# Adapters' output products as two 64-row tiles on two banks, with side work laid out anew

## The edit

`adapter` now works on one part at a time. The masked input has half the columns: 64 rows (8 sequences) of a group stand in one tile, the other 64 rows in the other, and each tile is multiplied with its own 64 rows of `b2T` or `a1T` onto 128 columns (8 sequences) of a bank. The two tiles of a pair write to the two banks of the two halves m; in part 1 the banks are exchanged. Both halves are complete after part 1. The mask holds 8 sequences for each half of the partitions, and one VectorE instruction of 256 columns masks both groups. The u of a block goes to a gate bank in place of `mlp[1]`. The side work of TensorE, ScalarE and VectorE is put on other steps, and some f32r products are cut in two halves of the columns. Before the loop the adapters' products of the first two blocks take the same form.

```diff
@@ -62,7 +63,7 @@
         ident = sb("ident", [P, P])
-        mask = sb("mask", [P, NQ, QB])
+        mask = sb("mask", [P, NQ // 2, QB])
         wT = sb("wT", [P, 2 * C, D])
         wh_rest = sb("wh_rest", [P, C, D])
         wh_part = sb("wh_part", [P, 2, C, D], F16)
...
@@ -105,8 +106,8 @@
         xT = sb("xT", [P, 2, C, TOK])
-        u_sb = sb("u_sb", [P, G, TB, NQ, QB])
-        v_sb = sb("v_sb", [P, G, TB, NQ, QB])
+        u_sb = sb("u_sb", [P, G, TB, NQ // 2, QB])
+        v_sb = sb("v_sb", [P, G, TB, NQ // 2, QB])
         hid = sb("hid", [P, C, TOK])
         hid_hi, hid_lo = (sb(f"hid_{w}", [P, C, TOK], F32R) for w in ("hi", "lo"))
         z_hi, z_lo = (sb(f"z_{w}", [P, C, TOK], F32R) for w in ("hi", "lo"))
...
@@ -281,12 +285,13 @@
                 if g == G - 1:
                     mm.then_inc(made, 1)
-            def project_x(n, g, bnk=mlp[1], c0=0):
+            def project_x(n, g, bnk=None, c0=0):
                 if g == 0:
                     pe.wait_ge(x_landed[n % 2], 16 * (n // 2 + 1))
-                    if bnk is mlp[1]:
-                        pe.wait_ge(z_made, 4 * (n - 1) + 2)
-                project(2, xT[:, n % 2, :, :], g, u_made, bnk, c0)
+                    wait(pe, gate_out, 2 * TB * (n - 2))
+                project(2, xT[:, n % 2, :, :], g, u_made, pre_gate[(n - 1) % 2][1] if bnk is None else bnk, c0)
             def project_hid(n, g, bnk=None):
...
@@ -303,10 +308,7 @@
             def down_base(n, m, k, banks=mlp):
                 if k == 0 and banks is mlp and n > 0:
-                    if m == 0:
-                        pe.wait_ge(z_made, 4 * n)
-                    else:
-                        pe.wait_ge(u_masked, 2 * (n + 1))
+                    pe.wait_ge(z_made, 4 * n - 2 * m)
                 product(banks[m][:, :], down, xT[:, n % 2, k, :], m, k, start=(k == 0))
             def up_base_f32(m, k):
...
@@ -325,30 +327,42 @@
                         pe.wait_ge(hid_hi_made, 4 * (n - 1) + 2 * (max(k, m) + 1))
                     if part == "hl":
                         pe.wait_ge(hid_lo_made, 4 * (n - 1) + 2 * (k + 1))
-                    parts_product(mlp[m][:, :], up_hi, up_lo, hid_hi[:, k, :], hid_lo[:, k, :], m, k, part,
+                    cols = slice(0, TOK) if half is None else half_of(half)
+                    parts_product(mlp[m][:, cols], up_hi, up_lo, hid_hi[:, k, cols], hid_lo[:, k, cols], m, k, part,
                                   start=(k == 0 and part == "hh"))
-            def adapter(rows, bank, src, m, groups, made):
-                for g in groups:
-                    mm = pe.matmul(by_batch(bank[:, :])[:, :, g * BG:(g + 1) * BG], rows[:, g, m * P:(m + 1) * P],
-                                   src[:, g, :, :, :].rearrange("p s j b -> p s (j b)"), start=False,
-                                   stop=(g == G - 1), skip_group_check=True)
-                if G - 1 in groups:
-                    mm.then_inc(made, 1)
-            def down_adapter(n, m, groups=(0, 1), banks=mlp):
-                pe.wait_ge(u_masked, 2 * (n + 1))
-                adapter(b2T, banks[m], u_sb, m, groups, mid_made)
-            def up_adapter(n, m, groups=(0, 1)):
-                pe.wait_ge(v_masked, 2 * n + groups[-1] + 1)
-                adapter(a1T, mlp[m], v_sb, m, groups, mlp_made)
+            def adapter(n, rows, banks, src, part, begun, made):
+                if part == 1:
+                    pe.wait_ge(begun, 2 * (n + 1))
+                for g in range(G):
+                    for i in range(2):
+                        m = (i + part) % 2
+                        b0 = g * BG + i * BG // 2
+                        mm = pe.matmul(by_batch(banks[m][:, :])[:, :, b0:b0 + BG // 2],
+                                       rows[i * HP:(i + 1) * HP, g, m * P:(m + 1) * P],
+                                       src[i * HP:(i + 1) * HP, g, :, :, :].rearrange("p s j b -> p s (j b)"),
+                                       start=False, stop=(g == G - 1 and part == 1), skip_group_check=True,
+                                       tile_position=(i * HP, 0))
+                        if g == G - 1:
+                            mm.then_inc(begun if part == 0 else made, 1)
+            def down_adapter(n, part, banks=mlp):
+                pe.wait_ge(u_masked, n + 1)
+                adapter(n, b2T, banks, u_sb, part, mid_begun, mid_made)
+            def up_adapter(n, part):
+                pe.wait_ge(v_masked, n + 1)
+                adapter(n, a1T, mlp, v_sb, part, mlp_begun, mlp_made)
             def gate_bias(n, m, start):
-                if start:
+                if start and n > 0:
                     wait(pe, gate_out, 2 * TB * (n - 1))
+                    pe.wait_ge(v_masked, n + 1)
                 pe.matmul(pre_gate[n % 2][m][:, :], b_part[:, m * P:(m + 1) * P], ones_bf[:, :],
                           start=start, stop=False, skip_group_check=True)
...
@@ -359,16 +373,19 @@
                                zp[:, 0, k, half * SH:(half + 1) * SH, :, 1].rearrange("p s b -> p (s b)"),
                                m, k, stop=stop)
-            def gate_z(n, m, k, part):
+            def gate_z(n, m, k, part, half=None):
                 made = z_lo_made if part == "hl" else z_hi_made
-                first = part == "hh" and k == 1 and m == 0
+                first = part == "hh" and k == 1 and m == 1
                 if first:
-                    pe.wait_ge(v_masked, 2 * (n + 1))
+                    wait(pe, gate_out, 2 * TB * (n - 1))
+                    if n < LAST:
+                        pe.wait_ge(u_masked, n + 2)
                 pe.wait_ge(made, 4 * (n - 1) + 2 * (2 - k))
-                parts_product(pre_gate[n % 2][m][:, :], wz_hi, wz_lo, z_hi[:, k, :], z_lo[:, k, :], m, k, part,
+                cols = slice(0, TOK) if half is None else half_of(half)
+                parts_product(pre_gate[n % 2][m][:, cols], wz_hi, wz_lo, z_hi[:, k, cols], z_lo[:, k, cols], m, k, part,
                               start=first)
             def keep_busy():
...
@@ -381,64 +398,65 @@
                 if mid and s == 0:
                     project_hid(n + 1, 0)
                     project_hid(n + 1, 1)
-                    up_base(n + 1, 1, 0, ("hh",))
+                    up_base(n + 1, 0, 0, ("hh",))
                 if mid and s == 1:
-                    up_base(n + 1, 1, 0, ("lh", "hl"))
-                    up_base(n + 1, 1, 1, ("hh",))
-                    gate_bias(n + 1, 1, True)
+                    up_base(n + 1, 0, 0, ("lh",))
+                    up_base(n + 1, 1, 0, ("hh", "lh"))
+                    up_base(n + 1, 1, 1, ("hh",), 0)
                 if mid and s == 2:
-                    up_base(n + 1, 1, 1, ("lh", "hl"))
-                    up_base(n + 1, 0, 0, ("hh", "lh"))
+                    up_base(n + 1, 1, 1, ("hh",), 1)
+                    up_base(n + 1, 1, 0, ("hl",))
+                    up_base(n + 1, 0, 0, ("hl",))
+                    up_base(n + 1, 1, 1, ("lh",))
                 if mid and s == 3:
-                    up_adapter(n + 1, 1, (0,))
-                    up_base(n + 1, 0, 0, ("hl",))
-                    up_base(n + 1, 0, 1, ("hh",))
+                    up_base(n + 1, 0, 1, ("hh", "lh"))
+                    up_base(n + 1, 1, 1, ("hl",))
                 if mid and s == 4:
-                    up_adapter(n + 1, 1, (1,))
-                    up_base(n + 1, 0, 1, ("lh", "hl"))
+                    up_base(n + 1, 0, 1, ("hl",))
+                    up_adapter(n + 1, 0)
                 if mid and s == 5:
-                    up_adapter(n + 1, 0)
+                    up_adapter(n + 1, 1)
+                    gate_bias(n + 1, 0, True)
                 if front and s == 6:
                     project_x(n + 2, 0)
                     project_x(n + 2, 1)
-                if mid and s == 6:
+                if front and s == 7:
+                    down_base(n + 2, 1, 0)
+                if front and s == 8:
+                    down_base(n + 2, 1, 1)
+                if front and s == 9:
+                    down_base(n + 2, 0, 0)
+                if front and s == 10:
+                    down_base(n + 2, 0, 1)
+                if front and s == 11:
+                    down_adapter(n + 2, 0)
+                if mid and s == 11:
                     gate_z(n + 1, 0, 1, "hh")
-                if mid and s == 7:
+                if front and s == 12:
+                    down_adapter(n + 2, 1)
+                if mid and s == 12:
                     gate_z(n + 1, 1, 1, "hh")
+                if mid and s == 13:
                     gate_z(n + 1, 0, 1, "lh")
                     gate_z(n + 1, 1, 1, "lh")
-                    gate_bias(n + 1, 0, False)
-                if front and s == 8:
-                    down_base(n + 2, 0, 0)
-                if front and s == 9:
-                    down_base(n + 2, 0, 1)
-                if front and s == 10:
-                    down_adapter(n + 2, 0)
```

(138 more changed lines are left out.)

## What the kernel has to compute

```python
# first layer; a1, b1, a2, b2 of shape (B, D, 8) come from a small network on the conditioning
u = jnp.einsum('btd,bdr->btr', x, a2)
mid = jnp.einsum('btd,dl->btl', x, base_down) + jnp.einsum('btr,blr->btl', u, b2)
mid = jax.nn.gelu(mid, approximate=False)
v = jnp.einsum('blr,btl->btr', b1, mid)
out = jnp.einsum('btl,kl->btk', mid, base_up) + jnp.einsum('bkr,btr->btk', a1, v)
z = x + (x + out)
# second layer, 256 steps one after the other
gate = jax.nn.sigmoid(h @ Wh.T + z_t @ Wz.T + b)
h = jnp.tanh(h * (1.0 - alpha) + gate * z_t)
# result: z + the h of every token
```

## Baseline

| | |
|---|---|
| time, median of 3 runs | 422.01 us (421.55 to 422.25) |
| profiled execution: its time, its span | 421.61 us, 419.9 us |
| busy: TensorE matmul, VectorE, ScalarE, GpSimd | 408.7, 365.0, 273.0, 27.9 us |
| chain that ended last | TensorE 83%, VectorE 7%, DMA 5%, ScalarE 3% |
| products of the adapters on the chain (L333, on `mlp`) | 14% |
| granted TensorE clock, mean | 1.0 |

### One profiled run, no edit

One profiled execution on the slowest core, in us unless ns is written; L12 is line 12 of the kernel. 1 busy time (PEld: TensorE's weight loads), 2 busy tenths in 40 slices (PEclk: granted clock), 3 DMA queues, 4 the chain that ended last, 5 costly groups with the idle time before them and its releaser, 6 DMA issues.

```text
span 419.9 us, 13533 instructions
## 1 busy us (share of the span) xinstructions
PE 408.7 (97%) x4777; PEld 294.5 (70%) x4808; DVE 365.0 (87%) x1833; ACT 273.0 (65%) x1736; POOL 27.9 (7%) x39
## 2 busy tenths in 40 slices
PE   6989999999999999999999999999999999999997
PEld 3446777777776767677776767677777767676664
DVE  3445889999999999999999999999999999999886
ACT  2123666776767676776767676777777676767554
POOL 2000001010100001010100001010101000010000
PEclk9999999999999999999999999999999999999999
DMA  7980236342443626352524436363424335160301
GB/s 280 423 333 2 102 101 102 94 78 59 110 69 102 102 102 101 102 96 65 102 47 115 89 102 101 102 104 98 80 66 103 64 108 97 52 102 2 50 3 52
DMA packets 11450, 42.66 MB, mean 102 GB/s; under 512 B 1491, under 2 KB 2166, under 8 KB 10358
## 3 DMA queue, kind: packets, MB, share of 16 engines
q0 software_dynamic: 4176, 15.21, 22.2%
q1 hardware_dynamic: 7200, 26.58, 18.1%
q10 hardware_dynamic: 6, 0.00, 0.0%
HBM read 18.19 MB, written 23.59 MB: 100 GB/s over the span
## 4 chain that ended last, share of the span: by engine, by line
PE 83%; DVE 7%; DMA 5%; ACT 3%; SPq 1%; issue 1%; DVEq 0%; ACTq 0%
PE pre_gate L451 27%; PE mlp L300 25%; PE mlp L333 14%; PE pre_gate L300 12%; DMA w<-in_W 5%; DVE pre L762 3%; PE pre_gate L276 2%; PE mlp L276 2%; DVE h_lo L771 2%; ACT pre L621 1%; DVE pre L753 1%; ACT h_hi L629 1%; SPq L193 1%; ACT z_hi L607 0%; PE pre_gate L333 0%
## 5 line engine op out<-in xcount | busy, mean ns | idle before, releaser
L762 DVE TENSOR_TENSOR_SCAN pre<-zp,pre 128x64 f32<-128x64 f32 x512 | 121.3, 283 | 26.7 <-ACT pre L621 2.3
L451 PEld LDWEIGHTS pre_gate<-h_hi,wh_part 128*128 128x128 f16 x1530 | 80.0, 96 | 77.5 <-ACT h_hi L629 75.7
L621 ACT ACTIVATE pre<-pre_gate 128x32 f32<-128x32 f32 x512 | 85.1, 182 | 62.1 <-DVE pre L753 34.9
L451 PE MATMUL pre_gate<-h_hi,wh_part 128*128 128x32 f16 x1530 | 117.6, 178 | 2.9 <-ACT h_hi L629 0.9
L753 DVE SCALAR_TENSOR_TENSOR pre<-h_all,leak_col,zp 128x32 f32<-128x32 f32 x510 | 106.2, 254 | 0.0
L451 PE MATMUL pre_gate<-h_all,wT 128*128 128x32 f32 x510 | 101.7, 282 | 0.0
L771 DVE TENSOR_TENSOR h_lo<-h_all,h_hi 128x32 f16<-128x32 f32 x510 | 81.4, 186 | 2.8 <-ACT h_all L630 2.7
L629 ACT ACTIVATE h_hi<-pre 128x32 f16<-128x32 f32 x256 | 50.6, 198 | 48.8 <-DVE pre L762 48.8
L451 PEld LDWEIGHTS pre_gate<-h_all,wT 128*128 128x128 f32 x510 | 75.9, 188 | 0.3
L630 ACT ACTIVATE h_all<-pre 128x32 f32<-128x32 f32 x512 | 72.1, 195 | 0.0
L451 PE MATMUL pre_gate<-h_lo,wh_part 128*128 128x32 f16 x765 | 71.5, 177 | 0.0
(11 more groups left out here) (123 smaller groups left out, 450.3 us busy)
## 6 DMA issues: line engine op xcount, KB each, us to landing
xT<-in_x SPq DMA_DIRECT2D x16, 512.0 KB, 4.2
w<-in_W SPq DMA_DIRECT2D x8, 1024.0 KB, 15.4
out<-h_all POOLq DMA_DIRECT2D x15, 512.0 KB, 5.3
out<-z_hi SPq DMA_DIRECT2D x14, 512.0 KB, 5.0
out<-z_lo POOLq DMA_DIRECT2D x14, 512.0 KB, 5.1
wT<-in_Wt SPq DMA_DIRECT2D x1, 512.0 KB, 10.6
out<-yT SPq DMA_DIRECT2D x1, 512.0 KB, 2.6
down<-in_down SPq DMA_DIRECT2D x1, 256.0 KB, 2.7
```

The lines of the kernel that those rows point to most:

```text
L451: return pe.matmul(pre_gate[n % 2][m][:, s * B:(s + 1) * B], weights[:, m * P:(m + 1) * P], h, start=False, stop=stop, skip_group_check=True)
L621: act.activation(gl[c][:, :, 0], pre_gate[n % 2][c][:, s * B:(s + 1) * B], ACT.Tanh, scale=gate_scale).then_inc(gate_out, 1)
L762: dve.tensor_tensor_scan(pre[c].rearrange("p b j -> p (b j)"), zp[:, n % 2, c, s, :, :].rearrange("p b j -> p (b j)"), gl[c].rearrange("p ...
```

## Measured

The kernel now needs 1.0% more time.

The changed kernel takes 427.0 us (median, 424.61 to 431.48) where the kernel before takes 422.16 us beside it: a ratio of 1.0105, 95% interval 1.0087 to 1.0123. It is slower by 1%, against a forecast of 416.5 us. The profiled execution took 426.94 us. The ratio compares fast executions alone; the one of 431.48 us, at a mean granted clock of 0.979, is a slow one.

A forecast was written before the change was run, and what follows sets the result against it. TensorE was taken to bound the kernel, just above the recurrence's floor of 23.0 us a block; 3.5 us in 14 blocks, about 1 in the first and about 1 before the loop sum to 5.5, giving 416.5 us, 8 in 10 between 413.5 and 421.0.

The forecast's parts named there:

- half of 0.96 us: Adapter products on TensorE: with two 64-row tiles at once, a part of 128 columns takes 0.48 us; 1.9 us leave each block.
- the floor: Recurrence through TensorE, ScalarE and VectorE: 1.44 us a step, 23.0 us for 16 steps; a block with side work takes 23.30.
- the 3.5 us that were to be saved in 14 blocks: Blocks with side work: spreading TensorE's work anew saves 0.25 us in each of 14 blocks, 3.5 us.
- The forecast's own way to the slower side: Adapter parts: tiles don't overlap, 0.96 us a part, four steps 0.2 us over the floor; about 430 us, slower 0.18.
- The projection that was taken as evidence: Projection on TensorE: 32 products of 64 columns take 0.58 us, 18 ns each against 60 ns, so tiles overlap.
- the saving of 0.25 us a block: Blocks with side work: nearly every step falls under 1.44 us, saving an estimated 0.25 us in each of 14 blocks.
- about 0.07 us would be left: Steps with four f32r products or a projection with one more: some 0.07 us above the floor together.
- the first up-adapter precedes the loop: Before the loop: about 1 us saved where the first up-adapter, 1.9 us long, stands.
- its extra f32 products meet lighter steps: First block: about 1 us saved because its extra f32 products meet lighter steps.

## Afterwards

### Why the prediction was wrong

**The main cause.** The forecast held that a part, half of an adapter's two products on 64-row tiles, takes half of 0.96 us, 0.48 us. It took 0.65 us on the chain of waits, and 0.75 us from the start of the last gate product ahead of it to that of the next product behind it. Steps have room for 1.44 - 0.46 = 0.98 us of side work; a part and the f32r product put beside it need 0.65 + 0.43 = 1.08 us. So steps 4, 11 and 12 of a block rose to 1.52 to 1.54 us, and step 5 to 1.61 us, because VectorE's z, which stands ahead of the low part of h in VectorE's order, waited for the end of part 1: it started 0.18 us later after the scan ahead of it than in the next step, and ScalarE's z_hi, which follows it, stands ahead of the gate's tanh. These four steps cost 0.43 us more than 4 x 1.44 us, against 0.3 us that the steps above the floor had cost before: blocks 1 to 13 grew by 2.84 us, the largest share of the 5.3 us between the two traced executions. With half of each part left out (0.42 us on the chain) and nothing else moved, all four steps fell to 1.44 us and these blocks shrank by 5.84 us. With the f32r product moved from step 4 to step 3 alone, step 4 fell to 1.44 us and step 5 stayed at 1.60. So the failed step is the price of a part, 0.65 us and not 0.48 us; with it the 3.5 us that were to be saved in 14 blocks became a loss.

**Tiles overlap, but not for free.** That tiles side by side run at once was right: the instructions of a part start in pairs, within 0.01 us, and a pair takes 0.11 us. The forecast's own way to the slower side, tiles that do not overlap, did not happen; it was also priced too low, with 0.23 us of other work beside a part, where three of the four steps have an f32r product of 0.43 us. What the forecast left out are the ends of a part, between the whole array and two tiles and back: 0.28 us in all that did not shrink with the part, since half a part still took 0.42 us. The Trainium skill says of such a change, on the page "TensorEngine Tiling (Array Packing)" under Key Properties: tiles work independently of each other, and a change of the tiling mode drains TensorE. The trace agrees with both, as far as starts show it: 0.01 us within a pair, and 0.10 us where a whole-array instruction needs 0.02 us to follow the gates; what TensorE does in the lost time it does not show. The projection that was taken as evidence, 32 instructions on 128x32 tiles in 0.58 us, pays such ends once for 32 instructions; a part has eight. The price could have been read there before the change: from the last gate product to the next product on the whole array the projection takes 0.69 us, of which eight fours at their even spacing of 0.056 us are 0.45 us and the ends 0.24 us.

**The floor was right.** The forecast said that the recurrence sets 1.44 us a step, that TensorE stands some 0.3 us a block above it, and that about 0.07 us would be left. With half a part the block took 23.06 to 23.09 us, that is 0.07 us above 23.0. So the saving of 0.25 us a block was there for the taking with a part of 0.42 us; that 0.48 us would have done as well is an estimate (0.46 + 0.43 + 0.48 = 1.37 us a step), which no run shows. A margin of 0.07 us a step (0.98 less 0.48 less 0.43) was too thin for a number that no row had shown.

**The start gave nothing.** About 1 us was forecast where the first up-adapter precedes the loop. The time from the last load's landing to the first h_hi of the loop went from 17.42 to 17.57 us, and was 17.5 to 17.6 us in the four kernels of the experiments. The chain of waits around the first up-adapter (start, us, what), of the kernel before:

```profile
39.02 0.81 PE pre_gate L572 x8
39.83 1.81 PE mlp L333 x8
41.63 1.80 PE pre_gate L300 x8
```

and of the kernel after:

```profile
39.71 0.36 PE pre_gate L591 x4
40.08 0.65 PE mlp L344 x8
40.72 0.56 PE pre_gate L591 x4
41.28 0.69 PE mlp L344 x8
41.98 0.02 issue
42.00 0.43 DVE zp L752
42.44 0.04 issue
42.48 2.07 PE pre_gate L305 x8
```

The adapter itself went from 1.81 to 0.65 + 0.69 = 1.34 us. But before, the half m = 1 was complete while TensorE worked on m = 0, and VectorE made the first piece of its z in that time; now both halves are complete only after part 1, and z's 0.43 us stand on the chain. It is the same dependence that hurts step 5. The +0.82 us before it are the landing of the weights, which came between 26.6 and 27.5 us in the five kernels with the new form and at 26.3 us in the one trace of before; whether the change has to do with that stays open.

**The first block gained little.** About 1 us was forecast where its extra f32 products meet lighter steps. It went from 25.23 to 25.01 us, and to 24.50 us with half of each part left out: the same term again.

**The clock was not thought of.** In block 14 steps 11 and 12 have one f32r product each as side work. TensorE was busy for 3.19 of 4 us there, then the granted clock fell to 0.57 for 4 us, the lower of its two levels for most of them, and block 14 took 24.93 us in place of 23.19. With two products that nobody reads in each of these two steps TensorE was busy for 3.99 of 4 us, the clock stayed at 1.00, the block took 23.59 us and the kernel 424.97 us, a ratio to the kernel before of 1.0081 (1.0056 to 1.0106). So 1.34 us of block 14 are the clock's. The medians lie 2.0 us apart, but 0.5 us of that lies ahead of the loop in the two traces, and the interval overlaps that of the changed kernel (1.0087 to 1.0123). Of the 4.8 us by which the changed kernel is slower, the clock's share is thus an estimate, 1.3 to 2 us. That the empty steps bring the fall is likely and not shown: over all executions the mean clock was 0.998 or more in 2 of 8 of the changed kernel and in 8 of 11 with the added products, but in one trace, with a product moved from step 4 to step 3, the same two steps left TensorE as idle (3.18 of 4 us) and the clock stayed at 1.00. The other 0.40 us of block 14 are not the clock's: about 0.2 us are steps 4 and 5 with the up-adapter, as in the other blocks, and 0.2 us a step of 1.64 us, which stands in the trace with the clock up as well and in which a piece of VectorE's work begins late; why is open.

### What to carry to other kernels

A product cut into row tiles had a fixed price here, 0.28 us beside 0.45 us of work: look for such a price in the starts of single instructions of a tiled stretch that the kernel already has, weigh it against the number of instructions in a stretch, and do not price the cut by division. Before halving a resource's work, ask what the other side waits for: here both halves came complete only at the end, which put VectorE's work on the path twice. And when work is taken from TensorE, look at the stretches that become emptiest: the clock may fall there, and here that took back 1.3 us in one block.

### What was not expected of the hardware

- Instructions on two 64-row tiles start within 0.01 us and take 0.11 us a pair (128 columns of f32), but the first pair starts 0.10 us after the instruction on the whole array (0.02 us without tiles), the second pair follows after 0.21 us, and the next whole-array product after 0.21 us.
- The granted clock fell to 0.57 right after 4 us in which TensorE was busy for 3.19 us, and stayed at 1.00 after 3.99 us; but in another trace it stayed at 1.00 after 3.18 us at the same place. With half of each part left out it fell twice in that block.
